# A decoder layer on one core: attention's projections, turns and statistics moved to other steps of its loop, and the convolution's first two heads prepared in attention's last iterations

## What was changed

The steps of the pipeline are dealt out anew: the turn of the next batch's rows goes to steps 10 and 11 of the iteration before (into banks 1 and 2), its high and low parts to step 11 and to step 0; the v projections to steps 0 and 4, the q and k projections to 1, 2, 5 and 9, the output projection to 6 and 7, with the rotation moved accordingly. The statistics go from step 3 to 5, Newton's iteration from 4 to 6, the norm from 7 to 8, the residual bias on GpSimd from step 3 to 4. The turned y (yT) gets two buffers. Some of the convolution's tiles and semaphores live from before attention on. In the first iteration without a new batch, attention also loads and turns the contexts of heads 0 and 1 and forms their pairs, and splits head 0's (kv_lo on GpSimd in the last iteration); it loads head 0's taps and the gate weights. The convolution leaves these out and convolves head 0's first block at the start of its step -1.

```diff
+class Ahead:
+    def __init__(self, nc, ctx):
+        with nc.sbuf_tensor("wT_hi", [P, KT, 3 * C], F32R) as w_hi, nc.sbuf_tensor("wT_lo", [P, KT, 3 * C], F32R) as w_lo:
+            self.wT = w_hi, w_lo
+        self.kv_hi, self.kv_lo = (sb(f"kv_{w}0", [P, KT, PAIR], F32R)[:] for w in ("hi", "lo"))
+        self.pairs = [sb(f"pairs{i}", [P, KT, PAIR])[:] for i in range(2)]
...
-        yT_hi, yT_lo = sb("yT_hi", [P, KT, T], F32R), sb("yT_lo", [P, KT, T], F32R)
+        yT_hi, yT_lo = ([sb(f"yT_{w}{i}", [P, KT, T], F32R) for i in range(2)] for w in ("hi", "lo"))
...
-        QK_AT = (3, 4, 7, 9)
-        AFTER_QK = (4, 5, 8, 10)
-        ROTATED = (6, 7, 10)
+        QK_AT = (1, 2, 5, 9)
+        AFTER_QK = (2, 3, 6, 10)
+        ROTATED = (4, 5, 8)
...
 # SyncE
             def body(b0, b1, b2, b3):
+                if b2 and not b1:
+                    sp.wait_ge(qk_done, 4 * B)
+                    sp.wait_ge(v_done, 2 * B)
+                    load_ctx(0)
                 if b3:
...
                         sp.dma_start(xm[t * P:(t + 1) * P, row3, :], x_res[:, t, :]).then_inc(x_mid_stored, 16)
                 if b1:
                     stack_up(b1, 2)
+                if b2 and not b1:
+                    sp.wait_ge(taps_stored, 32)
+                    for w, dst in ((0, ahead.taps_hi), (1, ahead.taps_lo)):
+                        band = taps_d[w, 0, :]
+                        band = bass.AP(tensor=band.tensor, offset=band.offset, ap=[[1, P], [1, C]])
+                        sp.dma_start(dst.bitcast(F32), band).then_inc(ahead.taps_loaded, 16)
+                    sp.dma_start(ahead.gate_rows, gate_w).then_inc(S["gate_loaded"], 16)
+                    sp.wait_ge(S["ctx_turned"], 1)
+                    load_ctx(1)
...
 # GpSimd
-                    if s == 3 and b3:
-                        pool.wait_ge(res_loaded, b3.n * 16 + 16)
-                        bo_both = view(bo_rows[:], 0, [[0, NT], [1, C]])
-                        pool.tensor_tensor(x_res, x_res, bo_both, ALU.add).then_inc(res_biased, 1)
                     now = group_at(s, 3, b2, b3)
                     if now:
                         spread_inv(*now)
+                    if s == 5 and not b2 and b3 and not b1:
+                        pool.wait_ge(S["kv_hi_done"], 1)
+                        pool.tensor_tensor(ahead.kv_lo, ahead.pairs[0], ahead.kv_hi.bitcast(F32), ALU.subtract).then_inc(S["kv_lo_done"], 1)
...
+                    if s == 4 and b3:
+                        pool.wait_ge(res_loaded, b3.n * 16 + 16)
+                        bo_both = view(bo_rows[:], 0, [[0, NT], [1, C]])
+                        pool.tensor_tensor(x_res, x_res, bo_both, ALU.add).then_inc(res_biased, 1)
+                    if s == 6 and b0:
                         newton(b0)
...
 # ScalarE
                 if g == 0:
-                    ge(act, wo_done, b.n * 2)
-                act.activation(yT_hi[:, g, :], y_norm[:], ACT.Identity, bias=bias_v[:, g:g + 1]).then_inc(yt_hi_done, 1)
+                    ge(act, wo_done, b.n * 2 - 2)
+                act.activation(yT_hi[b.parity][:, g, :], y_norm[:], ACT.Identity, bias=bias_v[:, g:g + 1]).then_inc(yt_hi_done, 1)
...
+            def x_high(b, t):
+                act.wait_ge(xt_done, b.n * 2 + (t + 1))
+                ge(act, qk_done, b.n * 4)
+                act.activation(xT_hi[:, :, t * P:(t + 1) * P], g_bank[1 + t][:].rearrange("p (k t) -> p k t", k=KT),
+                               ACT.Copy).then_inc(xt_hi_done, 1)
...
-                    if s in (1, 2) and b1:
-                        t = s - 1
...
+                    if s == 0 and b1:
+                        x_high(b1, 1)
+                    if s == 11 and b0:
+                        x_high(b0, 0)
...
+                    if b2 and not b1:
+                        if s == 4:
+                            context_out(0)
+                        if s == 7:
+                            pairs_high()
+                        if s == 10:
+                            context_out(1)
...
+            def context_out(h):
+                act.wait_ge(S["ctx_turned"], h + 1)
+                ge(act, S["pairs_done"], h * 2)
+                src = ahead_bank[:].rearrange("p (k t) -> p k t", k=KT)
+                act.activation(ahead.kT[:, :, 0:P], src, ACT.Copy).then_inc(S["kT_out"], 1)
+                act.activation(ahead.kT[:, :, P:KX], src[:, :, 0:64], ACT.Copy).then_inc(S["kT_out"], 1)
+                act.activation(ahead.pairs[h][:, :, PAIR_AT[0]:PAIR_AT[0] + P], src, ACT.Square).then_inc(S["squares_done"], 1)
...
 # VectorE
+            def x_low(b, t):
+                dve.wait_ge(xt_hi_done, b.n * 2 + (t + 1))
+                cols = slice(t * P, (t + 1) * P)
+                dve.tensor_tensor(xT_lo[:, :, cols], g_bank[1 + t][:].rearrange("p (k t) -> p k t", k=KT),
+                                  xT_hi[:, :, cols].bitcast(F32), ALU.subtract).then_inc(xt_lo_done, 1)
...
+                    if s == 11 and b0:
+                        x_low(b0, 0)
+                    if s == 0 and b1:
+                        x_low(b1, 1)
...
-                    if s == 3 and b0:
+                    if s == 5 and b0:
                         norm_stats(b0)
-                    if s == 7 and b0:
-                        norm_apply(b0)
-                    if s in (6, 7) and b3:
-                        t = s - 6
+                    if s in (7, 8) and b3:
+                        t = s - 7
...
+                    if s == 8 and b0:
+                        norm_apply(b0)
+                    if b2 and not b1 and s in (5, 11):
+                        context_pairs((5, 11).index(s))
...
 # TensorE
-            def general(s, b1, b3):
+            def general(s, b0, b1, b3):
                 bank = g_bank[s % 3]
-                if s == 0 and b1:
-                    ge(pe, qk_out, b1.n * 4)
-                    turn_x(b1, 0)
-                if s == 1 and b1:
-                    ge(pe, v_out, b1.n * 2)
-                    turn_x(b1, 1)
-                if s in (2, 10) and b1:
-                    t = (2, 10).index(s)
...
+                if s in (0, 4) and b1:
+                    t = (0, 4).index(s)
...
+                if s == 10 and b0:
+                    if b3:
                         pe.wait_ge(x_mid_done, b3.n * 2 + 2)
-                    project_qk(b1, i, bank)
-                if s in (5, 6) and b3:
-                    t = s - 5
+                    pe.wait_ge(qk_out, b0.n * 4 - 1)
+                    turn_x(b0, 0)
+                if s == 11 and b0:
+                    turn_x(b0, 1)
+                if s in (6, 7) and b3:
+                    t = s - 6
...
                     general(s, b0, b1, b3)
+                    if b2 and not b1 and s in (3, 9):
+                        turn_context((3, 9).index(s))
...
+            turn_x(Batch(0, 0), 0)
+            turn_x(Batch(0, 0), 1)
             schedule(pe, body)
...
 # convolution
-            sp.dma_start(gate_rows[:], gate_w).then_inc(S["gate_loaded"], 16)
...
             def body(step):      # TensorE
+                if split and prepared(split, 1):
+                    convolve(split, 0)
-                if front:
+                if front and not prepared(front, 2):
                     pe.wait_ge(S["ctx_loaded"], front.n * 16 + 16)
```

More of the change, by code:

```diff
@@ L88, with sb @@
 CONST_LOADS = 3 + 3 * KT
+class Ahead:
+    def __init__(self, nc, ctx):
+        def sb(name, shape, dt=F32):
+            return ctx.enter_context(nc.sbuf_tensor(name, shape, dt))
+        with nc.sbuf_tensor("wT_hi", [P, KT, 3 * C], F32R) as w_hi, nc.sbuf_tensor("wT_lo", [P, KT, 3 * C], F32R) as w_lo:
+            self.wT = w_hi, w_lo
+        self.kv_hi, self.kv_lo = (sb(f"kv_{w}0", [P, KT, PAIR], F32R)[:] for w in ("hi", "lo"))
+        self.pairs = [sb(f"pairs{i}", [P, KT, PAIR])[:] for i in range(2)]
+        self.kT = sb("kT", [P, KT, KX])[:]
+        self.ctx_rows = sb("ctx_rows", [P, C])[:]
+        self.taps_hi, self.taps_lo = (sb(f"taps_{w}0", [P, C], F32R)[:] for w in ("hi", "lo"))
+        self.gate_rows = sb("gate_rows", [P, C + 2 * P])[0:CI, 0:C]
+        names = ("gate_loaded", "ctx_loaded", "ctx_turned", "kT_out", "squares_done", "pairs_done", "kv_hi_done", "kv_lo_done")
+        self.sems = {nm: ctx.enter_context(nc.semaphore("conv_" + nm)) for nm in names}
+        self.taps_loaded = ctx.enter_context(nc.semaphore("conv_taps_loaded0"))
 class Batch:
@@ L112, in schedule, with attention @@
         body(*batches(n))
-def attention(nc, x, Wqkv, bqkv, Wo, bo, cos_t, sin_t, ssm_kernel, ssm_D, x_mid, taps_d):
+def attention(nc, x, Wqkv, bqkv, Wo, bo, cos_t, sin_t, ssm_kernel, ssm_D, x_mid, taps_d, ctx_in, gate_w, ahead):
     with ExitStack() as ctx:
@@ L128, in attention @@
         x_res = w_stage[:, NT:2 * NT, :]
-        wT_hi, wT_lo = sb("wT_hi", [P, KT, 3 * C], F32R), sb("wT_lo", [P, KT, 3 * C], F32R)
+        wT_hi, wT_lo = ahead.wT
```

(136 more changed lines are left out.)

## The computation

```python
# x (16, 256, 512), ctx_2048 (16, 256, 512), all float32
x = x + attn(layernorm(x))              # 16 heads of 32, rotary q and k, causal, y @ Wo.T + bo
x = x + xattn(ctx, ctx, layernorm(x))   # k = v = ctx, q = layernorm(x)
x = x + ffn(layernorm(x))               # router, top 2 of 8, gelu, 512 -> 2048 -> 512

def xattn(k, v, q, ssm_kernel, D):      # (B=16, 256, L=512): 32 heads of 8 rows
    kv = einsum('bhil,bhjl->bijhl', k, v)
    y = irfft(rfft(kv, n=2*L) * rfft(ssm_kernel, n=2*L))[..., :L]
    out = y + kv * D
    return einsum('bijhl,bhil->bjhl', out, q)
```

## The kernel as it stood

| | |
|---|---|
| time, median of 3 runs | 2618.99 us (2616.6 to 2621.91) |
| profiled execution | 2622.41 us, span 2620.7 us |
| granted TensorE clock, mean | 0.984 |
| TensorE busy | 2506.5 us, 96% of the span |
| VectorE, ScalarE, GpSimd busy | 42%, 43%, 27% |
| first attention iterations to the start of the last (60 to 740 us) | TensorE busy 97.8 us of each 100 in 200 to 500 us |
| end of attention, start of the convolution (750 to 800 us) | TensorE busy 27.8 of 50 us, granted clock 0.76 |

### One profiled run, no edit

How to read it: one execution, slowest core, us unless ns; L and a number is a source line. 1 busy time by engine, 2 the same in 40 slices (tenths; PEclk the granted TensorE clock), 3 DMA queues, 4 the chain that set the end, 5 groups by cost and what they waited for, 6 DMA issues and landing times.

```text
span 2620.7 us, 42741 instructions
## 1 busy us (share of the span) xinstructions
PE 2506.5 (96%) x14856; PEld 2126.6 (81%) x14856; DVE 1096.2 (42%) x1977; ACT 1135.9 (43%) x2836; POOL 713.0 (27%) x675
## 2 busy tenths in 40 slices
PE   6999999999969999996999999999999999999998
PEld 5778788788849899995888888888888888888887
DVE  4555655555548898884312111221222112211221
ACT  3676766666656666664322222222222222222222
POOL 3444344343427788780000000000840000000000
PEclk8999999999989999997999999999999999999999
DMA  6575657566634555555311101110321011101100
GB/s 144 86 125 88 120 89 113 101 108 109 97 85 131 158 174 169 169 153 173 129 57 65 65 12 53 65 65 16 128 99 65 16 49 65 65 21 44 65 17 17
DMA packets 129940, 233.65 MB, mean 89 GB/s; under 512 B 12312, under 2 KB 20792, under 8 KB 129824
## 3 DMA queue, kind: packets, MB, share of 16 engines
q1 hardware_dynamic: 125104, 223.12, 35.2%
q0 software_dynamic: 2560, 8.39, 1.0%
q10 hardware_dynamic: 2160, 0.53, 0.1%
HBM read 131.18 MB, written 50.50 MB: 69 GB/s over the span
## 4 chain that ended last, share of the span: by engine, by line
PE 53%; DMA 0%; DVE 0%; ACT 0%; SPq 0%; issue 0%; DVEq 0%; ACTq 0%
PE moe_bank L744 18%; PE moe_bank L746 18%; PE moe_bank L745 18%; DMA w_stage<-in_w 0%; DVE w_lo L1373 0%; ACT L1317 0%; SPq L1240 0%; SPq L1244 0%; DVE x_rows L1404 0%; ACT w_hi L1303 0%; DVE h_lo L1387 0%; SPq L1232 0%; ACT hid L1317 0%; ACT h_hi L1321 0%; DVE tile_sum L1336 0%
## 5 line engine op out<-in xcount | busy, mean ns | idle before, releaser
L1387 DVE TENSOR_TENSOR h_lo<-hid,h_hi 128x512 fp32r<-128x512 f32 x256 | 183.1, 715 | 1075.6 <-ACT h_hi L1321 1075.6
L1317 ACT ACTIVATE hid<-moe_bank,b_cols 128x512 f32<-128x512 f32 x256 | 176.6, 690 | 1021.9 <-PE moe_bank L746 1021.9
L744 PE MATMUL moe_bank<-z_hi,w_hi 128*128 128x512 f32 x1024 | 399.1, 390 | 3.0 <-DVE w_lo L1373 3.0
L744 PE MATMUL moe_bank<-w_hi,h_hi 128*128 128x512 f32 x1024 | 398.5, 389 | 0.9 <-DVE h_lo L1387 0.9
L746 PE MATMUL moe_bank<-z_hi,w_lo 128*128 128x512 f32 x1024 | 398.8, 389 | 0.0
L745 PE MATMUL moe_bank<-z_lo,w_hi 128*128 128x512 f32 x1024 | 398.8, 389 | 0.0
L746 PE MATMUL moe_bank<-w_hi,h_lo 128*128 128x512 f32 x1024 | 398.4, 389 | 0.0
L745 PE MATMUL moe_bank<-w_lo,h_hi 128*128 128x512 f32 x1024 | 398.3, 389 | 0.0
L744 PEld LDWEIGHTS moe_bank<-z_hi,w_hi 128*128 128x128 f32 x1024 | 192.6, 188 | 43.2 <-issue 3.0
L744 PEld LDWEIGHTS moe_bank<-w_hi,h_hi 128*128 128x128 f32 x1024 | 192.2, 188 | 41.1 <-DVE h_lo L1387 1.3
L745 PEld LDWEIGHTS moe_bank<-z_lo,w_hi 128*128 128x128 f32 x1024 | 192.7, 188 | 40.0
(11 more groups left out here) (180 smaller groups left out, 4692.0 us busy)
## 6 DMA issues: line engine op xcount, KB each, us to landing
q_stack<-r_hi SPq DMA_DIRECT2D x64, 256.0 KB, 5.0
k_stack<-r_hi SPq DMA_DIRECT2D x64, 256.0 KB, 6.1
z_hi<-zT_d SPq DMA_DIRECT2D x16, 1024.0 KB, 7.6
z_lo<-zT_d SPq DMA_DIRECT2D x16, 1024.0 KB, 9.5
x_rows<-x_d SPq DMA_DIRECT2D x16, 1024.0 KB, 8.3
x_in<-in_x SPq DMA_DIRECT2D x16, 512.0 KB, 4.7
q_stack<-r_lo SPq DMA_DIRECT2D x32, 256.0 KB, 6.8
k_stack<-r_lo SPq DMA_DIRECT2D x32, 256.0 KB, 7.9
```

The lines of the kernel that those rows point to most:

```text
L744: pe.matmul(out, lhs[0], rhs[0], start=first, stop=False)
L1317: act.activation(hid[:, j % 2, :], h_bank[j % 4][:], ACT.Gelu_apprx_tanh, bias=b1_cols[:, e, j:j + 1]).then_inc(h_bank_free, 1)
L1387: dve.tensor_tensor(h_lo[:, j % 2, :], hid[:, j % 2, :], h_hi[:, j % 2, :].bitcast(F32), ALU.subtract).then_inc(h_low, 1)
```

## Measured

New time over old: 0.998, so close to no change.

The changed kernel takes 2612.19 us (median of 16 runs, 2607.86 to 2615.47); the kernel before, in as many runs beside it, takes 2617.1 us. The ratio is 0.998, with a 95% interval of 0.9973 to 0.9987: faster by 4.9 us, a fifth of a per cent. The sign was forecast, and the time lies in the range of 2598 to 2617 us, but the gain forecast was 11 us.

What follows compares the result with a forecast made beforehand. TensorE was taken to set the time inside attention. Gains of 10 us (iterations) and 9 us (convolution's start), less costs of 4, 2 and 2 us, gave -11 us: about 2608 us, range 2598 to 2617.

Steps and rivals of the forecast that it cites:

- The sign: Whole kernel: faster than before, chance 0.8; same 0.15, slower 0.05.
- The iterations: Attention's loop: two thirds of TensorE's 15.2 us wait for the turned rows' low part gained, -10 us.
- The start of the convolution: Between attention's last matmul and the first q: turn 7 to 8 us sooner, first block before it, -9 us.
- head 0's first block: Start of the convolution: convolved before the first turn of q, about 1.5 us of the 9 us gain.
- The second context: Attention's end: load issued behind step 8's stores, wanted at step 9, so TensorE stands about 4 us, +4.
- The hold of VectorE: Last iteration: GpSimd's kv_lo of 5.05 us holds VectorE's last low part of y, +2 us.
- The contexts' own work: Iteration without projections: the contexts' work on ScalarE, which paces it, adds about 2 us.

## Looking back

### Why the prediction was right in direction and too high in size

**The main cause.** The change moves two things against each other. Attention's new steps take away a wait in every iteration, worth 16.5 us in the traces by the time the last batch begins. The preparation of the first two heads then costs TensorE more at attention's end than it returns at the start of the convolution. With the new steps alone, without any preparation, the kernel took 2604.49 us, 12.5 less than before; with the preparation as the change has it, 2612.19, so the preparation took 7.7 us of that back. With the second context's load and head 0's kv_lo issued earlier, and all else as in the change, it took 2599.26. So the preparation is sound in itself (5.2 us better than none) and was spoiled by two waits.

**The iterations were to gain 10 us; they gained 16.5.** The prediction took two thirds of TensorE's wait of 1.1 us an iteration for the turned rows' low part, because the first v projection would stand only one step behind it and might wait there. It does not: from 60 to 720 us the trace after has no wait for it, and TensorE is busy in 100.0 of every 100 us from 100 to 700, where before it was 97.8 in most. Between the first maxima of the fourth and of the fifteenth batch an iteration took 44.84 us before (187.22 to 680.49 in 11) and 43.68 after (185.18 to 665.66). This term was mis-sized by a caution that no row supported. By the medians the new steps alone are worth 12.5 us for the whole kernel, with an interval of 9.4 to 16.5; of what lies between 12.5 and 16.5 us, 2.5 are lost again at attention's end (below), and the rest is open.

**The start of the convolution was to gain 9 us; it gained 9.4.** From the last batch's first store to x_mid to the first turn of q it was 23.4 us and is 14.1, since q no longer stands behind the pairs of two heads; at the convolution's first normed output the gain is 9.4. The size was right, the division was not: head 0's first block, which was to bring 1.5 us of it, now runs at 771.71 while TensorE has nothing else, but the first normed output is 8.0 us sooner and the first q 7.9, so the block brought nothing that can be seen.

**The second context was to cost 4 us; it cost 8.1.** The mechanism was named: its load stands in the queue's order behind the stores of x_mid of step 8, and TensorE wants it at step 9. The price was taken from one load of before, 5.0 us from issue to turn, of which it counted 4. Here the load went out at 734.27 us, behind two stores (729.40 to 732.88), two bands of taps and the gate weights; TensorE had already stood for 0.7 us by then, and the load took 7.4 us from issue to turn. What made it 7.4 us instead of 5.0 was not tried. Issued as soon as the first context was turned, ahead of all of these, the load cost no wait, and the kernel took 10.0 us less.

**The hold of VectorE was to cost 2 us; it cost 3.6.** The last low part of y was to be stopped by GpSimd's kv_lo. It took 4.04 us instead of 0.48 and ended 0.28 us after kv_lo. With kv_lo one iteration sooner, and nothing else changed, it took 0.48 us and the kernel 5.1 us less. The prediction had the hold right but sized it too small, though its own rows allowed more: an operation of 5.05 us can hold one of 0.48 for all that is left of it. The Trainium skill, page SBUF — State Buffer, section "SBUF: two separate sides", says that a VectorE operation with two SBUF inputs and a GpSimd operation that reads SBUF exclude each other for the whole instruction, whichever starts first. The traces agree: the low part of y (both inputs in SBUF) took 4.04, 3.47, 1.66 and 1.18 us in four places, each time ending within 0.3 us of GpSimd's end, while y_norm, with one input in PSUM, ran its usual 0.42 us inside kv_lo.

**The contexts' own work was to cost 2 us; about 4.2 are seen.** With both waits taken out, the stretch from VectorE's first row maxima of the last batch to that batch's first store is still 4.2 us longer than without preparation (45.2 against 41.0). This holds ScalarE's 5 us of copies, squares and kv_hi, TensorE's turns and whatever the clock does there; they were not told apart. The new steps by themselves make this stretch 2.5 us longer than before (41.0 against 38.6), which the prediction did not have; why was not tried.

**The ledger.** Over that stretch the changed kernel takes 17.9 us more than before: 2.5 for the new steps, 4.2 for the preparation's work, and 11.2 for the wait and the hold together (8.1 and 3.6 when read one by one). Forecast for this were 8. The forecast had 6.5 us too little gain in the iterations and 9.9 us too little loss at the end. These errors nearly cancelled, and that is why the time fell within the range: luck, not a confirmed sum. At the convolution's first normed output the trace is 8.0 us ahead, while the medians of the whole kernel differ by 4.9; the profiled execution before lies 5.3 us over its median and the changed one 2.3 under, so single traces are not exact to a few microseconds, and no run divides the rest.

### What to carry to other kernels

Work moved from the start of one stage into the drain of the one before was cheap here only once its load had been issued long before it (and even then some 4 us of it stayed): put the load ahead of everything in the queue that waits on late results, not behind. When a pipeline runs out, small operations of the other engines come onto the critical path, so a long GpSimd operation with SBUF operands belongs beside TensorE's busy iterations or VectorE's PSUM reads, and not beside a short VectorE operation with two SBUF inputs that TensorE waits for. A regular wait of 1 us in each iteration was worth its full size inside the loop, as no second wait stood right behind it, and a change made of two parts should be timed with each part alone.

### What the runs showed of the hardware

A VectorE operation of 0.48 us took 4.04 because GpSimd's subtraction of 5.22 us had begun 1.46 us before it, and with that subtraction an iteration sooner it took 0.48 again. The size, more than the fact, was unexpected.

The same hold stands in the changed kernel's steady iterations, where it costs nothing that can be seen. Since the rotation and the residual bias changed steps, two low parts of the rotated rows in each iteration (r_lo, both inputs in SBUF, 0.68 us alone) run beside GpSimd: from 80 to 700 us 28 of them took 1.77 to 2.31 us, and in the kernel before none took more than 0.94. TensorE waits for none of them. GpSimd's bias, which began while the first of such a pair ran, took 2.87 us against 2.36 to 2.42 before:

```profile
464.49 1.43 POOL L357 TENSOR_TENSOR q_rot<-q_rot,q_sin 128x512 f32<-128x512 f32 x1
...
464.70 1.77 DVE L555 TENSOR_TENSOR r_lo<-q_rot,r_hi 128x512 fp32r<-128x512 f32 x1
...
465.88 2.87 POOL L361 TENSOR_TENSOR w_stage<-w_stage,bo_rows 128x1024 f32<-128x1024 f32 x1
...
466.99 2.31 DVE L555 TENSOR_TENSOR r_lo<-q_rot,r_hi 128x512 fp32r<-128x512 f32 x1
```

TensorE stood for 8.1 us and then ran at the lower level: the same four turns of the second context took 1.11 us behind the standstill and 0.60 where there was none, and the granted clock was 0.51 from 740 to 750 us. What the lower clock cost beyond the standstill is small and not settled. Issuing the load early gave 9.1 us up to the last batch's first store where the wait had been 8.1, with 0.6 of it from a shorter hold of VectorE, and 7.2 us (45.2 against 52.4) where the wait had been 7.7 and kv_lo was early in both kernels. The Trainium skill, page TensorE: Matmul & The Clock Gate, section "What's actually happening", names the two levels, 1.2 and 2.4 GHz, and the engine's recent activity as what chooses between them. By that the trace agrees: the fall to 0.51 stands behind a standstill of 8.1 us.
